# Table rests by identity matmuls and ScalarE copies for four of ten tables in a DLRM tower

## The diff under test

Tables 2 to 5 of the turn (all of 8 blocks of 125 rows) get their rest in another way. TensorE multiplies the raw table by the identity (float32) and adds the product of the negative identity and the rounded values (float32r) in PSUM (the two banks `gb`, free in the first step), four blocks of 128 columns at a time; ScalarE then copies the PSUM to the float32r part of the table. The two matmul groups of table i+1 stand in TensorE's order before the transposes and the lookup of table i. The raw buffer is released by TensorE's matmuls. In the first step's DMA queue, the load of table 8 now stands before the next ids of tile 0.

```diff
--- before.py
+++ after.py
@@ -30,6 +30,8 @@
 
 TURN = FIRST + list(LATE)
 RAW = 3
+
+BY_PE = (2, 3, 4, 5)
 IDA = 5
 EARLY = 1
 
@@ -82,6 +84,11 @@
     return rows + list(range(NZ, NIN))
 
 
+def rests(i, by_pe):
+
+    return sum((j in BY_PE) == by_pe for j in range(i + 1))
+
+
 def wait(eng, sem, value):
 
     if not isinstance(value, int) or value > 0:
@@ -126,6 +133,7 @@
         rown_i = sb("rown_i", [KR, sum(sorted(set(KT)))], i32)
         rown = sb("rown", [KR, sum(sorted(set(KT)))], fp32)
         ident = sb("ident", [P, P], fp32)
+        minus = sb("minus", [P, P], fp32r)
         zrow = sb("zrow", [P, NF, ZROW], fp32)
         zin = [sb(f"zin{s}", [P, KC * P], fp32) for s in range(2)]
         h0 = sb("h0", [P, KC, PAIR], fp32)
@@ -168,6 +176,8 @@
         s_raw = [sem(f"table_loaded{i}") for i in range(RAW)]
         s_round = sem("tables_rounded")
         s_rest = sem("tables_rest_made")
+        s_minus = sem("negative_identity_built")
+        s_pr, s_prf = sem("tables_rest_in_psum"), sem("tables_rest_copied")
         s_w1, s_w2 = sem("first_layer_loaded"), sem("other_layers_loaded")
         s_rows = [[sem(f"gathered{s}_{g}") for g in range(TG)] for s in range(2)]
         s_t, s_tf = sem("transposed"), sem("transposed_copied")
@@ -198,7 +208,9 @@
 
             def load_table(i):
 
-                wait(sp, s_rest, i + 1 - RAW)
+                if i >= RAW:
+                    by_pe = i - RAW in BY_PE
+                    sp.wait_ge((s_rest, s_pr)[by_pe], rests(i - RAW, by_pe))
                 f = TURN[i]
                 src = tables[ONEHOT[f]].rearrange("(p t) d -> p t d", t=KT[f])
                 for a, b in ((0, WIDE), (WIDE, KR)):
@@ -225,11 +237,9 @@
             load_table(2)
             load_table(3)
             load_onehot_ids(IDA, NOH, s_idb[1])
-            for i in range(4, 8):
+            for i in range(4, len(FIRST)):
                 load_table(i)
             load_next_ids(0, 0)
-            for i in range(8, len(FIRST)):
-                load_table(i)
 
             load_next_ids(0, 1)
             for i in range(len(FIRST), NOH):
@@ -347,7 +357,8 @@
                 dve.memset(emb[s][:, P * NF:EMB], 0.0).then_inc(s_zero, 1)
             dve.memset(y[:, :], 0.0).then_inc(s_y, 1)
             for i, f in enumerate(FIRST):
-                split_table(i)
+                if i not in BY_PE:
+                    split_table(i)
                 if i == 0:
                     dve.wait_ge(s_rown, 1)
                 make_onehot(0, f)
@@ -407,7 +418,7 @@
                 act.wait_ge(s_m, p * 4 + (u + 1))
                 if u == 0:
 
-                    act.wait_ge(s_rest, NOH)
+                    act.wait_ge(s_rest, rests(NOH - 1, False))
                 if u < 2:
                     for c in range(2):
                         ins = act.activation(h1[:, 2 * u + c, :], mb[u][:, c * PAIR:c * PAIR + PAIR], ACT.Relu,
@@ -425,6 +436,12 @@
                 act.wait_ge(s_raw[i % RAW], 32 * (i // RAW + 1))
                 act.activation(tab[f][:, 0, :, :], raw[i % RAW][:, 0:KT[f], :], ACT.Copy).then_inc(s_round, 1)
 
+            def copy_rest(i):
+                f = TURN[i]
+                act.wait_ge(s_pr, rests(i, True))
+                act.activation(tab[f][:, 1, :, :], gb[0:KR, 0:KT[f] * D].rearrange("p (t d) -> p t d", d=D),
+                               ACT.Copy).then_inc(s_prf, 1)
+
             def first_step():
                 for s in range(2):
                     load_dense(0, s)
@@ -434,6 +451,8 @@
                         round_table(1)
                     if i + 2 < len(FIRST):
                         round_table(i + 2)
+                    if i + 1 in BY_PE:
+                        copy_rest(i + 1)
                     if i in GROUP0:
                         copy_transposed(0, *GROUP0[i])
                     if i == EXTRA0 and SKIP:
@@ -482,6 +501,8 @@
                 src = xb[c // 2][:, c % 2 * P:c % 2 * P + P] if s == 0 else lb[c]
                 return act.activation(h1[:, c, s * P:s * P + P], src, ACT.Relu, bias=b1s[:, c:c + 1])
 
+            act.wait_ge(s_ident, 2)
+            act.activation(minus[:, :], ident[:, :], ACT.Copy, scale=-1.0).then_inc(s_minus, 1)
             act.wait_ge(s_rowi, len(set(KT)))
             act.activation(rown[:, :], rown_i[:, :], ACT.Copy).then_inc(s_rown, 1)
             act.wait_ge(s_zero, 4)
@@ -521,13 +542,14 @@
                 first = isinstance(p, int) and p == 0
                 if first:
                     pe.wait_ge(s_round, lookup_number(0, f) + 1)
-                    pe.wait_ge(s_rest, lookup_number(0, f) + 1)
+                    by_pe = lookup_number(0, f) in BY_PE
+                    pe.wait_ge((s_rest, s_prf)[by_pe], rests(lookup_number(0, f), by_pe))
                 if at == 0:
 
                     wait(pe, s_xf, sum(x < j - 1 for x in SHARE0) if first else p * NS + (NS0 - NS + j - 1))
                 if f in LATE:
 
-                    pe.wait_ge(s_rest, NOH)
+                    pe.wait_ge(s_rest, rests(NOH - 1, False))
                 for half in range(2):
                     pe.wait_ge(s_oh, n * 2 + (half + 1))
                     slot = block_slot(p, f, half)
@@ -538,6 +560,19 @@
                                             start=(t == 0 and part == 0), stop=(t == KT[f] - 1 and part == PARTS - 1))
                     ins.then_inc(s_used, 1)
 
+            def rest_of_table(i):
+
+                f = TURN[i]
+                pe.wait_ge(s_round, i + 1)
+
+                wait(pe, s_prf, rests(i, True) - 1)
+                for t in range(0, KT[f], 4):
+                    n = min(4, KT[f] - t)
+                    dst = gb[0:KR, t * D:(t + n) * D]
+                    pe.matmul(dst, ident[0:KR, 0:KR], raw[i % RAW][:, t:t + n, :], start=True, stop=False)
+                    ins = pe.matmul(dst, minus[0:KR, 0:KR], tab[f][:, 0, t:t + n, :], start=False, stop=True)
+                ins.then_inc(s_pr, 1)
+
             def transpose_rows(p, s, g):
                 pe.wait_ge(s_rows[s][g], gathered(p, g))
                 wait(pe, s_tf, group(p, s, g) - 1)
@@ -603,6 +638,8 @@
 
             def first_step():
                 for i, f in enumerate(FIRST):
+                    if i + 1 in BY_PE:
+                        rest_of_table(i + 1)
                     if i in GROUP0:
                         transpose_rows(0, *GROUP0[i])
                     if i == EXTRA0 and SKIP:
@@ -680,6 +717,7 @@
             for i in range(WARM):
                 pe.transpose(tb[0][:, 0:P], ident[:, :], ident[:, :])
             pe.wait_ge(s_zero, 4)
+            pe.wait_ge(s_minus, 1)
             first_step()
             with pe.Fori(1, NPAIR + 1) as p:
                 step(p)
```

## What the kernel has to compute

```python
e = jnp.stack([tbl_f[ids[:, f]] for f in range(27)], axis=1)      # 2048 x 27 x 128
z = jnp.einsum('bnd,bmd->bnm', e, e)[:, i, j]                     # i, j = triu_indices(27, k=1): 2048 x 351
h = jnp.concatenate([z, dense_ctx], axis=1)                       # 2048 x 367
h = jnp.maximum(h @ W_top1 + b_top1, 0.0)                         # 367 x 512
h = jnp.maximum(h @ W_top2 + b_top2, 0.0)                         # 512 x 256
y = h @ W_top3                                                    # 256 x 1
```

## The kernel as it stood

| | before |
|---|---|
| median of 3 runs | 375.41 us (375.11 to 379.39) |
| profiled execution: its own time | 378.54 us |
| profiled execution: span | 376.7 us |
| mean granted TensorE clock | 0.977 of full speed |
| TensorE matmuls busy | 347.8 us (92%) |
| VectorE busy | 255.5 us (68%) |
| ScalarE busy | 166.5 us (44%) |
| GpSimd busy | 263.1 us (70%) |

### Its profile

One profiled execution on the slowest core, in us unless ns is written; L12 is line 12 of the kernel. 1 busy time (PEld: TensorE's weight loads), 2 busy tenths in 40 slices (PEclk: granted clock), 3 DMA queues, 4 the chain that ended last, 5 costly groups with the idle time before them and its releaser, 6 DMA issues.

```text
span 376.7 us, 15088 instructions
## 1 busy us (share of the span) xinstructions
PE 347.8 (92%) x6339; PEld 323.7 (86%) x6339; DVE 255.5 (68%) x760; ACT 166.5 (44%) x216; POOL 263.1 (70%) x282
## 2 busy tenths in 40 slices
PE   8577874999999999999999999999999999999876
PEld 8567874999989998899989998899989999899776
DVE  3999983397769756793868756793768756792121
ACT  3375620465228442465228442465218442464332
POOL 5777777777777777777777777777777777777000
PEclk9789998699999999999999999999999999999999
DMA  6996349232222323232222323132222223221000
GB/s 162 243 231 153 80 106 243 53 87 59 60 81 59 84 51 91 52 89 54 68 76 57 86 50 91 50 85 57 59 81 61 82 56 87 53 55 51 14 0 3
DMA packets 26824, 30.68 MB, mean 81 GB/s; under 512 B 10053, under 2 KB 20805, under 8 KB 26810
## 3 DMA queue, kind: packets, MB, share of 16 engines
q0 software_dynamic: 8768, 17.97, 18.2%
q1 hardware_dynamic: 6554, 7.80, 8.4%
q10 hardware_dynamic: 11488, 4.72, 5.5%
HBM read 30.46 MB, written 0.01 MB: 81 GB/s over the span
## 4 chain that ended last, share of the span: by engine, by line
PE 84%; POOL 7%; issue 6%; DMA 2%; ACT 1%; DVE 0%; POOLq 0%
PE xb L537 41%; PE gb L560 14%; PE mb L581 10%; PE tb L545 9%; PE mb L590 6%; POOL rows L261 6%; PE mb L572 1%; DMA rows<-tbl,idx 1%; PE xb L667 1%; PE mb L600 1%; DMA idx<-ids 1%; PE mb L693 1%; POOL h L270 1%; ACT emb L384 0%; PE tb L667 0%
## 5 line engine op out<-in xcount | busy, mean ns | idle before, releaser
L261 POOL DMA_INDIRECT rows<-tbl,idx x272 | 260.3, 957 | 84.9 <-issue 80.5
L310 DVE TENSOR_SCALAR onehot<-idb,rown 125x256 fp32r<-125x256 uint16 x694 | 213.6, 380 | 71.1 <-PE xb L537 70.8
L537 PE MATMUL xb<-onehot,tab 125*128 125x256 f32 x1388 | 188.4, 291 | 0.0
L537 PEld LDWEIGHTS xb<-onehot,tab 125*128 125x128 f32 x1388 | 175.1, 196 | 1.0 <-DVE onehot L310 0.2
L384 ACT ACTIVATE emb<-tb 128x384 f32<-128x384 f32 (+1 forms) x80 | 85.3, 1091 | 52.4 <-PE tb L545 52.4
L376 ACT ACTIVATE emb<-xb 128x512 f32<-128x512 f32 (+1 forms) x47 | 49.2, 1047 | 73.7 <-PE gb L560 38.4
L560 PE MATMUL gb<-emb 128*32 128x27 f32 x4096 | 53.9, 196 | 12.6 <-issue 6.9
L560 PEld LDWEIGHTS gb<-emb 128*32 128x32 f32 x4096 | 45.0, 109 | 22.4 <-issue 16.8
L545 PE MATMUL tb<-ident,rows 128*128 128x128 f32 x272 | 44.8, 286 | 10.2 <-DMA rows<-tbl,idx 8.6
L545 PEld LDWEIGHTS tb<-ident,rows 128*128 128x128 f32 x272 | 32.3, 145 | 15.2 <-DMA rows<-tbl,idx 11.3
L581 PE MATMUL mb<-h,w1s 128*128 128x256 f32 x168 | 38.6, 379 | 0.0
(11 more groups left out here) (48 smaller groups left out, 72.5 us busy)
## 6 DMA issues: line engine op xcount, KB each, us to landing
idb<-ids_h ACTq DMA_DIRECT2D x14, 320.0 KB, 6.6
rows<-tbl,idx POOLq DMA_INDIRECT x272
raw<-tbl SPq DMA_DIRECT2D x4, 448.0 KB
raw<-tbl SPq DMA_DIRECT2D x3, 560.0 KB
h<-tbl SPq DMA_DIRECT2D x2, 448.0 KB
h<-tbl SPq DMA_DIRECT2D x1, 560.0 KB
w1s<-w SPq DMA_DIRECT2D x1, 512.0 KB
w2s<-w SPq DMA_DIRECT2D x1, 512.0 KB, 6.0
```

The source lines that it names most:

```text
L261: pool.indirect_dma_start(out=rows[s][:, j, :], out_offset=None, in_=tables[f][:, :], in_offset=bass.IndirectOffsetOnAxis(ap=idx[s][:, f:f ...
L310: ins = dve.tensor_scalar(onehot[slot][:, i, :], idb[0:KR, f, :], rown[:, tcol[KT[f]] + t:tcol[KT[f]] + t + 1], None, ALU.is_equal)
L537: ins = pe.matmul(dst, tab[f][:, part, t, :], onehot[slot][:, i, :], start=(t == 0 and part == 0), stop=(t == KT[f] - 1 and part == PARTS ...
```

## Forecast, written ahead of the run

TensorE was taken to bound the kernel, waiting in the first step for gathered rows. Added matmuls of 11.9 us, less absorbed waits of 4.7, 0.7 and 1.2 us, gave net about +5.3 us: 380.7 us, range 376.3 to 384.3 us.

## Measured

The kernel needs nearly the same time, 0.46% more.

| | before | after |
|---|---|---|
| median of 20 runs | 377.33 us (375.11 to 381.28) | 378.06 us (376.26 to 381.01) |
| ratio, 95% interval | | 1.0046 (1.0025 to 1.0067) |
| profiled execution: its own time | 378.54 us | 377.76 us |
| profiled execution: span | 376.7 us | 375.9 us |
| mean granted TensorE clock | 0.977 | 0.982 |

By the ratio the changed kernel is slower by 0.46%, 1.7 us of 377 (0.9 to 2.5 us); the two medians alone lie only 0.7 us apart.

The account below looks back on a forecast made before the run.

Parts of the forecast that it names:

- VectorE's 5 us buy nothing: First step: four VectorE subtractions removed, about 1.3 us each, some 5 us; no TensorE wait answers to them, so no gain.
- A later TensorE stays late to the end: After the first step TensorE hardly waits, so leaving that step late carries the net +5.3 us to the end.
- Price of the matmuls, 11.9 us: TensorE, first step: 1.19 us a group, 9.5 us for four tables, plus up to 2.4 us for low clock.
- What the gaps hold, 6.6 us: TensorE's first-step gaps absorb 4.7 us of row waits, about 0.7 us at the start, about 1.2 us of ScalarE waits.

## Looking back

### Why the prediction was right in direction and too high in size

The main cause of the measured loss is the work that TensorE got in the first step, the identity matmuls. Two runs split the change. With the matmuls added and VectorE's subtractions kept, the ratio to the kernel before was 1.0092 (1.0058 to 1.0126). With the subtractions dropped and no matmuls, it was 1.0004 (0.9968 to 1.0039). The whole change gave 1.0046 (1.0025 to 1.0067) over 20 runs, and 1.0101 (1.0053 to 1.0149) in a repeat of 6. What was taken from VectorE was worth nothing that can be measured (to within 1.3 us); what was put on TensorE cost all of it. The new place of table 8's load in the queue is in both of these runs, so it is not what tells them apart; it was not tried alone.

How the matmuls cost it is less simple than their own time. By the traces that time outgrew TensorE's gaps by only 0.7 us; the other 1.8 us are a wait and slower lookups at the end of the first step, which the prediction did not have.

The prediction was 380.7 us (5.3 us or 1.4% above 375.41 us) with a range of 376.3 to 384.3 us. That the measured 378.06 us lies inside says little: so does the kernel before with its 377.33 us over 20 runs. The median of three from which I started was 1.9 us low. That the size came out no further off was also luck in part, since the sum was too high by 4.6 us on the matmuls and the gaps, and left out a wait worth 1.8 us.

- **VectorE's 5 us buy nothing: right.** VectorE was full from 15 to 52 us before, but TensorE's waits there ended with gathered rows, but for one of 1.2 us for ScalarE. Without the subtractions VectorE only waited for ScalarE and for table loads.
- **A later TensorE stays late to the end: right.** With 5.1 us of extra transposes put on TensorE between the first step and step 1, the kernel took 5.2 us longer (ratio 1.0138, 1.0095 to 1.0182). The shift read from single traces is less sure: with the next ids loaded earlier in the kernel before, step 1's products started 3.6 us later in the trace, but the ratio was 1.0022 (0.9984 to 1.0061).
- **Price of the matmuls, 11.9 us: too high, and part of it counted twice.** This is the step that failed. The sum took 2.4 us a table, and 2.4 us more for a low clock during the first one. In the trace the four tables took 10.8 us (4.2 us for the first, 2.19 us for each other). A group of 512 columns took 1.09 us against 1.19 us in the sum. The two records of a float32 matmul start 0.43 us apart; that makes 0.86 us for the float32 matmul and leaves 0.23 us for the float32r one, a split that is worked out and not read. The Trainium skill says, in "FP8 and Floating Point Precision", TensorE Precision Notes, that true float32 makes four passes through the array; the trace agrees (0.86 against 0.23 us). The larger error is the clock: the low stretch was added to the first table, but the stretch only moved. The 16 lookups that had run in it at 3.76 us now ran at full clock in 2.16 us, and the transposes ahead of them gave back another 0.4 us. So the net price was 10.8 - 2.0 = 8.8 us. Even the low stretch is not certain: in a second trace of the changed kernel the four tables ran at full clock, in 9.0 us.
- **What the gaps hold, 6.6 us: too small.** The sum counted 4.7 us of waits for rows, 0.7 us at the start and 1.2 us of waits for ScalarE. They held 8.1 us: 1.3 us because the matmuls began at 14.48 us, before the first rows landed at 15.75 us, and 6.8 us up to the last rows. From the end of the second lookup to the start of the last transposes the kernel before took 21.7 us, the changed one 21.5 us with 6.6 us of matmuls in it.
- **Not foreseen: a new wait at the end of the first step, 1.8 us.** With the gaps filled, TensorE's lookups came later, ScalarE's copies and roundings behind them too, and VectorE subtracted table 6 at 32.5 us instead of 29.9 us. TensorE's last 36 lookups then started 1.2 us later behind the last transposes (1.04 us of it a wait for one-hot blocks) and took 5.14 us instead of 4.56 us. By trace: 8.8 - 8.1 + 1.8 = 2.5 us, the shift of step 1's first products (46.9 to 49.4 us). The forecast was 5.3 us, the timed loss 1.7 us in the first timing (0.9 to 2.5 us) and 3.8 us in the repeat (2.0 to 5.6 us), whose interval still holds the forecast.
- **The new wait is not the cause by itself.** With table 6 rounded earlier, VectorE's subtraction came 2.85 us sooner, but TensorE then waited 3.1 us for rows and the ratio was 1.0097. With the next ids loaded earlier the rows were in time, but table 8 was late, and the ratios were 1.0121 and, with both edits, 1.0101. In the second trace of the changed kernel TensorE waited for rows (1.08 us), and step 1's products started at the same 49.4 us. Around 42 to 44 us three chains (rows, one-hot blocks, the last table load) end close together.
- **Left open:** why the last rows of the first step land at 43.4 to 44.0 us where the matmuls are in and the rows were waited for, and at 41.7 to 42.0 us where they are not, though their gathers are issued at about the same time (37.5 to 38.2 us). A candidate is the load of 320 KB of ids that ScalarE issues behind its copies of the lookups: at 36.7 to 36.9 us in the changed kernel and in the one with the matmuls alone, at 34.3 us in the kernel before, and it takes 6.6 to 7.1 us there. In the changed kernel the gathers issued while it was in flight landed after 3.6 to 5.5 us, those behind it after 2.6 us. With the load moved to 28.8 to 32.1 us, gathers issued at 39.6 to 41.2 us landed after 2.4 to 3.6 us, against 4.1 to 4.7 us in the kernels that issue it at 36.7 to 36.9 us. Against it speaks the kernel with table 6 rounded earlier: its load was issued at 34.8 us, as before, and its last rows still took 5.2 us. The Trainium skill says, in "DMA: Bandwidth & Descriptors", Issuing engines are not separate DMA queues, that transfers of all issuing engines interleave on the same 16 DMA engines; these landings agree with that, but no run isolated it.

### What to carry to other kernels

An engine that shows full over a stretch does not set its pace if the engine behind it waits for something else; ask whose arrival ended the waits before giving its work away. Splitting such a change into removal alone and addition alone tells in two runs which half pays. When work fills gaps, count a low-clock stretch once, since it can move with the start of the work or not come at all, and expect the next wait in line to take over where a gap has been filled.

### What the runs showed of the hardware that was not expected

- In the first pass through its loop TensorE stops two or three times inside the products or right behind them, 4.3 to 6.9 us together in the ten traces, with no wait that the profile shows, at the time when the weights and the last table are being loaded (61.3 to 66.2 us before: 4.88 us). In later passes these stops are gone. That first pass lasted 52.7 us in one trace of the kernel before and 49.0 to 50.8 us in the nine others, where the rest of the span agreed within 0.4 us (277.1 to 277.5 us). One trace a side would have told a gain of 0.8 us where 20 runs tell a loss.
- In the kernel with table 6 rounded earlier, after 3.1 us without work at 40 to 43 us, the granted clock of TensorE fell from 1.00 to 0.50 in 44 to 46 us (2.4 to 1.2 GHz), and 36 lookups took 6.06 us instead of 4.56 us: a wait of 3.1 us cost 1.5 us more behind it. It need not be so: in the second trace of the changed kernel TensorE waited 3.3 us, until 14.85 us, and its clock stayed at 1.00. The stretches of the kernel with table 6 rounded earlier (each line: stretch, us, busy us and instructions of each engine, granted clock, DMA share, GB/s):

```profile
40.00:42.00 2.00, 0.32 (x3) 0.11 (x1) 2.00 (x8) 1.18 (x1) 1.70 (x2) 1.00 0.56 138
42.00:44.00 2.00, 0.59 (x5) 0.60 (x6) 2.00 (x7) 0.00 (x0) 1.39 (x3) 0.99 0.16 39
44.00:46.00 2.00, 2.00 (x12) 2.00 (x11) 2.00 (x7) 1.21 (x1) 1.70 (x2) 0.50 0.23 66
```
